# Moving small copies between engines and reordering two runs of matmuls in a cross-attention kernel

**Trace summary.** One profiled execution on the slowest core, in us unless ns is written; L12 is line 12 of the kernel. 1 busy time (PEld: TensorE's weight loads), 2 busy tenths in 40 slices (PEclk: granted clock), 3 DMA queues, 4 the chain that ended last, 5 costly groups with the idle time before them and its releaser, 6 DMA issues.

```text
span 49.4 us, 1372 instructions; the slowest of 8 cores (48.4 to 49.4 us)
## 1 busy us (share of the span) xinstructions
PE 43.3 (88%) x580; PEld 30.8 (62%) x580; DVE 29.5 (60%) x68; ACT 16.0 (32%) x29; POOL 8.2 (17%) x27
## 2 busy tenths in 40 slices
PE   1999999977989979999999999989999499999700
PEld 1999855575969634767583974673858298455200
DVE  0992000396081998126979719989979989800610
ACT  0090000779200003500244097498830614222000
POOL 4994000032070000000000000000005990000000
PEclk9999999999999999999999999999999999999999
DMA  0699999899999999996002148979750100000043
GB/s 0 93 271 217 251 244 308 313 336 235 326 340 332 345 303 332 373 381 257 25 0 63 17 130 217 132 152 94 58 144 2 29 4 13 0 0 0 0 157 109
DMA packets 3234, 8.15 MB, mean 165 GB/s; under 512 B 416, under 2 KB 1357, under 8 KB 3229
## 3 DMA queue, kind: packets, MB, share of 16 engines
q1 hardware_dynamic: 3085, 7.87, 57.2%
q10 hardware_dynamic: 144, 0.21, 1.5%
HBM read 7.49 MB, written 0.33 MB: 158 GB/s over the span
## 4 chain that ended last, share of the span: by engine, by line
PE 47%; DMA 27%; SPq 8%; DVE 6%; ACT 3%; issue 2%; ACTq 1%; DVEq 0%
DMA wks<-in_wks 27%; PE ps_s L450 6%; PE ps_p L331 5%; PE ps_p L338 5%; PE ps_s L355 4%; PE ps_o L429 4%; PE ps_p L281 4%; PE ps_t L419 4%; SPq L230 3%; PE ps_t L362 2%; DVE pT L715 2%; SPq L229 2%; PE ps_o L362 2%; PE ps_t L355 2%; DVE rz L710 2%; PE ps_o L326 2%
## 5 line engine op out<-in xcount | busy, mean ns | idle before, releaser
L456 PE MATMUL ps_s<-zeros 128*128 128x128 bf16 x44 | 4.7, 307 | 1.1 <-DVE zeros L737 1.1
L835 POOL COPY v_pad<-v_all 120x128 f32<-120x128 f32 (+1 forms) x6 | 1.4, 275 | 23.0 <-DMA v_all<-v_b 23.0
L456 PEld LDWEIGHTS ps_s<-zeros 128*128 128x128 bf16 x44 | 4.5, 147 | 1.1 <-DVE zeros L737 1.1
L261 PE MATMUL ps_o<-xq 128*128 128x320 f32 (+1 forms) x12 | 3.8, 453 | 0.0
L756 DVE COPY q_pad<-ps_o 128x128 f32<-128x128 f32 x2 | 0.5, 286 | 5.4 <-PE ps_o L261 5.4
L355 PE MATMUL ps_s<-kx,qs 32*128 32x128 f32 x48 | 3.5, 281 | 0.0
L735 DVE COPY wkh<-wk 128x256 f32<-128x256 f32 x4 | 2.3, 617 | 1.8 <-DMA wk<-in_wk 1.8
L664 DVE TENSOR_REDUCE q_pad<-ps_s 128x8 f32<-128x616 f32 (+1 forms) x4 | 2.4, 651 | 1.3 <-PE ps_o L355 1.3
L355 PEld LDWEIGHTS ps_s<-kx,qs 32*128 32x128 f32 x48 | 2.9, 186 | 0.5 <-issue 0.5
L829 POOL COPY wkh<-wk 128x256 f32<-128x256 f32 x2 | 1.5, 762 | 8.8 <-DMA wk<-in_wk 8.8
L419 PE MATMUL ps_t<-rz,spread_of 32*128 32x128 f32 x32 | 2.3, 282 | 0.7 <-DVE rz L710 0.7
(11 more groups left out here) (124 smaller groups left out, 99.0 us busy)
## 6 DMA issues: line engine op xcount, KB each, us to landing
wks<-in_wks SPq DMA_DIRECT2D x2, 640.0 KB, 11.9
wv<-in_wv SPq DMA_DIRECT2D x2, 640.0 KB, 14.6
wvs<-in_wvs SPq DMA_DIRECT2D x2, 640.0 KB, 16.5
wk<-in_wk SPq DMA_DIRECT2D x2, 384.0 KB, 8.9
xq<-in_xq SPq DMA_DIRECT2D x2, 288.0 KB, 4.2
cc<-in_cc SPq DMA_DIRECT2D x1, 512.0 KB, 6.5
wk<-in_wk SPq DMA_DIRECT2D x2, 256.0 KB, 7.5
wo<-in_wo SPq DMA_DIRECT2D x2, 160.0 KB
```

The source lines that it names most:

```text
L261: mm = nc.tensor.matmul(ps_o[:, b, 0:C], xq[k][:, b * S:(b + 1) * S], xq[k][:, T2:T2 + C], start=(k == 0), stop=(k == 1))
L456: nc.tensor.matmul(ps_s[:, 0, 0:128], zeros[:, :], zeros[:, :], start=True, stop=True)
```

**Old kernel.**

| what | measured |
|---|---|
| time, median of 3 runs | 50.73 us (50.7 to 52.37) |
| the profiled execution's own time | 51.12 us |
| its span, slowest core (all cores) | 49.4 us (48.4 to 49.4) |
| granted TensorE clock, all slices | full |
| TensorE / VectorE / ScalarE / GpSimd busy | 88% / 60% / 32% / 17% |
| largest piece of the chain that ended last | DMA of `wks`, 13.22 us, ends 18.49 us |
| ScalarE: end of the last exponential, start of the next work (L622) | 36.19 us, 38.69 us |
| ScalarE L622: end | 39.71 us |
| VectorE: end of `divide_last`; duration of `divide(0)` | 36.43 us; 1.20 us |
| TensorE: end of `small_sums`, of `sum_groups(1)`, of the transposes L385 | 36.63, 37.64, 38.65 us |
| DMA `v_pad<-v_small`: first issue starts, last large packets | 37.43 us, about 39.75 us |

**Reference program.**

```python
q = _heads(hidden_states @ to_q_w)                 # 16 x 128 x 320, 20 heads of 16
h_txt = _sdpa(q, _heads(ehs_txt @ to_k_w), _heads(ehs_txt @ to_v_w))
h_obj = _sdpa(q, _heads(ehs_obj @ to_k_object_w), _heads(ehs_obj @ to_v_object_w))
h_oth = _sdpa(q, _heads(ehs_oth @ to_k_others_w), _heads(ehs_oth @ to_v_others_w))
h_ip = _sdpa(q, _heads(ehs_ip @ to_k_ip_w), _heads(ehs_ip @ to_v_ip_w))
out = _merge(h_txt) + _merge(h_obj) + _merge(h_oth) + _merge(h_ip)
out = out @ to_out_w + to_out_b + residual         # to_out_w is 320 x 320
```

**Change tried.** VectorE gives the copies into `v_small` to ScalarE, where they stand behind the last exponential. GpSimd takes over one of ScalarE's rearrangements of weights, the first, and has a semaphore for it; VectorE rearranges its first weights ahead of two other copies. TensorE makes the first half of chunk 0's text keys ahead of the query transposes, and `output(0, 1)` ahead of `heads_of(1, 0)`.

```diff
@@ TensorE
             def wait_for_weights(g, k, c):
-                pe.wait_ge((wk_upper, wk_lower)[k // 2], 2 * g + c + 1)
-
-            def text_keys(c):
-                for k in range(KC):
+                if g == 0 and c == 0 and k == 0:
+                    pe.wait_ge(wk_first, 1)
+                else:
+                    pe.wait_ge((wk_upper, wk_lower)[k // 2], 2 * g + c + k // 2)
+
+            def text_keys(c, steps):
+                for k in steps:
...
             turn_groups()
+            pe.wait_ge(c_in, 16)
+            text_keys(0, range(2))
             for b in range(B):
                 pe.wait_ge(q_out[b], 1)
             turn_queries(0)
-
-            pe.wait_ge(c_in, 16)
-            for c in range(2):
-                text_keys(c)
+            text_keys(0, range(2, KC))
+            text_keys(1, range(KC))
...
             output(0, 0)
             pe.wait_ge(ot_out, 3)
+            output(0, 1)
             pe.wait_ge(p_norm, 4)
             heads_of(1, 0)
-            output(0, 1)
             pe.wait_ge(p_norm, 6)
             heads_of(1, 1)
@@ ScalarE
             def weights_in_heads(g):
                 act.wait_ge(w_k_half[g], 16)
-                for c in range(2):
+                for c in range(1 - g, 2):
...
             exponentials(3)
+            act.wait_ge(cleared, 1)
+            act.wait_ge(small_done, 1)
+            for to, of in in_slots(v_small, ps_p[0:B * TOK, 1, 0:C]):
+                copied = nc.scalar.activation(to, of, ACT.Copy)
+            copied.then_inc(small_out, 1)
             act.wait_ge(e_turned, 1)
@@ VectorE
+            weights_in_heads(0)
             dve.wait_ge(turned, 1)
             nc.vector.tensor_copy(spread_of[:, :, :].rearrange("p i k -> p (i k)"), ps_p[:, 1, :]).then_inc(ind_out, 1)
...
-            weights_in_heads(0)
             weights_in_heads(1)
...
             divide_last()
-            dve.wait_ge(cleared, 1)
-            dve.wait_ge(small_done, 1)
-            for to, of in in_slots(v_small, ps_p[0:B * TOK, 1, 0:C]):
-                copied = nc.vector.tensor_copy(to, of)
-            copied.then_inc(small_out, 1)
             divide(0)
             invert_sums(1)
@@ GpSimd
+            pool.wait_ge(w_k_half[0], 16)
+            to, of = in_heads(wkh[0], wk[0], 0, 0)
+            nc.gpsimd.tensor_copy(to, of).then_inc(wk_first, 1)
             for g in range(2):
                 pool.wait_ge(w_k[g], 16)
```

More of the change, by code:

```diff
@@ L153, in build @@
         turned, qs_out, ind_out = sem("turned"), [sem(f"qs_out{c}") for c in range(NC)], sem("ind_out")
-        wk_upper, wk_lower, wk_last = sem("wk_upper"), sem("wk_lower"), sem("wk_last")
+        wk_first, wk_upper, wk_lower, wk_last = (sem(n) for n in ("wk_first", "wk_upper", "wk_lower", "wk_last"))
         k_done, kx_out, ks_done, ks_out, k_small = (sem(n) for n in ("k_done", "kx_out", "ks_done", "ks_out", "k_small"))
```

**Predicted.** The prediction took the wks load to bound the front and the DMA of v_small to limit the heads' gain. It summed 50.73 - 0.6 - 0.35 = 49.8 us, with 80% between 49.3 and 50.5 us.

**After the run.** The kernel now needs 1.2% less time.

The changed kernel takes 50.3 us (median of 20 runs; before 50.97 us over as many). The ratio is 0.9881, with a 95% interval of 0.9859 to 0.9904: faster by 1.2%, about 0.6 us. Forecast were a gain of 0.95 us and a time of 49.8 us.

What follows compares the result with a forecast made beforehand.

Steps and rivals of the forecast that it cites:

- small copies: Copies into v_small moved to ScalarE: TensorE's 0.73 us gap before the second spread closes, heads then need v_small's DMA; 0.6 us.
- the tail: Reordered last outputs and heads: two head groups and two output pairs set together save up to 0.29 + 0.17 us; counted 0.35 us.
- the key stage: Text keys and shared weight rearrangements before 18.5 us: any gain or loss is swallowed by TensorE's wks load wait; counted zero.
- an eviction of heads: In the tail, ahead of the last outputs: may take back some of the reordering's saving, which was counted as 0.35 us.
- The forecast way to the other side: GpSimd copy and VectorE's early weight wait delay keys past the wks load by over 0.95 us: about 51.0 us; slower by over 2%: 0.06.

**Why the prediction was right in sign and range, and half wrong in its sum.**

**The main cause.** The kernel became 0.6 us faster (ratio 0.9881), and 0.50 us of that come from two places in the last quarter: with the small copies and the new order of the tail, but the key stage of before, the mean span of the eight cores fell from 48.73 to 48.22 us. With `output(0, 1)` moved ahead of `heads_of(1, 0)` and nothing else, it fell by 0.31 us and the time to 0.9909 of before. Moving the small copies from VectorE to ScalarE alone gave 0.22 us of mean span, too little for the time of the slowest core to resolve (ratio 0.999, 0.9956 to 1.0024). Each of these spans is good to about 0.1 us, and the traces give the two places about the same, 0.24 and 0.26 us.

**Small copies, forecast 0.6 us: the term was mis-sized.** The prediction took VectorE's copies out of the chain and let the 0.73 us gap close in which TensorE stood ahead of its second spread (the matmuls that spread the inverse sums over rows, which the heads follow); it did close. But it placed the end of the DMA that brings the small values to the heads near 39.80 us, where its last packets showed in the trace. What releases the heads is the semaphore behind them, and that came later, at 40.21 us by the semaphore events of the trace before (core 0). After the change 3.04 us pass from the end of the copies into `v_small` (35.97 us on core 1) to the first heads (39.01 us): 0.69 us for the first issue, 2.08 us until the second transfer has landed, the rest between. Laid on the trace before, where the copies ended at 37.33 us, the DMA would have let the heads go at 37.33 + 3.04 = 40.37 us, and they began at 40.56 us behind the spread. The slack was 0.19 us, not 0.76. With 0.06 us from the copies themselves (0.61 us on VectorE, 0.55 us on ScalarE) that nearly makes up the 0.26 us that the trace shows. The DMA view of core 1 after the change, 36 to 41 us in slices of 0.125 us, shows both transfers: the last data packet of the second starts in the slice that ends at 38.5 us (it is done at 38.55 us), and the chain has the transfer land at 38.87 us.

```profile
GB/s 0 0 0 0 0 0 0 0 0 0 0 82 21 62 0 0 41 41 62 21 0 0 0 0 0 0 0 0 0 0 0 131 0 0 0 0 0 0 0 0
```

The Trainium skill, on the page "DMA: Bandwidth & Descriptors", section "Why a DMA increments its semaphore by 16 and not by 1", says that each engine's last descriptor is the write to the semaphore, which lands only after that engine's data. The trace agrees: 0.32 us lie between the last data packet and the landing. Another 0.14 us pass until TensorE starts.

Part of this wait is the order of issue, since the second transfer is issued 0.73 us behind the first. With the second issued from ScalarE's queue instead, 3.42 us passed from the small sums to the heads and not 3.67, though the chain of that trace no longer names the DMA: the last transfer landed 0.32 us earlier, counted from the copies, and the heads still started 0.20 us behind it on every core. What the rest of the wait could be cut to was not tried. The time of that kernel (ratio 0.9878) did not show the gain.

**The tail, forecast 0.35 us: right in size, in part by luck.** Alone it gave 0.31 us. The forecast took up to 0.46 us for two groups of heads and two pairs of outputs set together, and 0.11 us off for an eviction of heads. The eviction took next to nothing, and the heads gave less. Two groups of heads in a row were forecast at 0.87 us, since the first two took that. Those stand behind matmuls of their own shape; behind outputs the two groups take 1.01 us. So one entry into the shape is saved and not two, 0.15 us (1.16 to 1.01) instead of 0.29. The outputs gave 0.19 us (1.46 to 1.27) instead of 0.17, and the last outputs took 0.03 us more. Inside the whole change the tail shows 0.24 us, as the first heads, now behind a wait, take 0.64 us instead of 0.57.

**The key stage, forecast zero because the loads swallow it: wrong as a reason, nearly right as a size.** This is the first text keys ahead of the query transposes, with the first weights rearranged on GpSimd. The prediction read one core, the slowest, where TensorE waited 0.34 us for the load of `wks`, and let that wait swallow any lead. Six of the eight cores waited for no such load, and changed alone this stage took 0.22 us off the mean span (ratio 0.9922), though one of the six, core 1, then ran into the load for 0.27 us. Within the whole change it added 0.06 us: the old wait for the queries, 0.37 us on core 0, has become a wait for the first rearranged weights, which was between nothing and 1.7 us, depending on core and execution. Where TensorE waited, the keys started 0.83 to 0.85 us after the first half of the key weights had landed (GpSimd's copy is 0.65 us of that); with the key stage changed alone, on most cores that moment came before TensorE was ready for the keys, and in the whole change run again it came after on all eight. That is one execution of each; why the load lands when it does is open.

**The sum.** Forecast were 0.6 + 0.35 + 0 = 0.95 us; the traces and the mean spans give 0.26 + 0.24 + 0.06 = 0.56 us, and the measured ratio 0.6 us of 50.97. Of the missing 0.39 us, 0.34 us are the small copies, that is the heads' wait for the DMA. The forecast 49.8 us was counted from a before of 50.73 us; over 20 runs it was 50.97 us, so 0.24 us of the 0.5 us between 49.8 and 50.3 us lie there. The forecast way to the other side, GpSimd's copy delaying the keys past all savings, came only in part: the wait for that copy is there, but the key stage as a whole did not make the kernel slower.

**What to carry to other kernels.**

When work is taken off the path ahead of a join, work out the release time of every other input of the join, and for a DMA count from the issue to the first instruction it releases, not to the last packet seen: here the second-latest input was ready 0.19 us ahead of the latest, so 0.73 us of idle time was worth 0.26 us. A short piece that a chain calls "issue" can hide such an input, so look there for the landing too. Count what a reordering of matmuls saves in changes of shape between neighbours (here 0.14 us to enter a run of head matmuls, some 0.1 us per run of outputs). And before a stage is written off as bound by a load, look at all cores: the one that the profile shows may be slow for that very reason.

**What was not expected of the hardware.**

VectorE's three multiplies in `divide_last` took 1.36 us on some cores and 1.54 us on others. The longer times fall where GpSimd copied values into `v_pad` meanwhile: 1.54 to 1.55 us on the three cores where the two overlap by over 1 us, 1.45 us on the two with some 0.45 us, 1.36 us on the three with 0.1 us or none. Timeline of VectorE after the change, core 3 and then core 4:

```profile
35.31 1.55 DVE L714 TENSOR_TENSOR prob<-prob,share 128x616 f32<-128x616 f32 x3
35.14 1.36 DVE L714 TENSOR_TENSOR prob<-prob,share 128x616 f32<-128x616 f32 x3
```

Timeline of GpSimd on the same two cores:

```profile
35.67 1.94 POOL L841 COPY v_pad<-v_all 120x128 f32<-120x128 f32 x6 [20.87 <-DMA v_all<-v_b]
36.41 0.71 POOL L841 COPY v_pad<-v_all 120x128 f32<-120x128 f32 x3 [22.36 <-DMA v_all<-v_b]
```

On core 3 the copies begin amid the multiplies, and the six take 1.94 us; on core 4 they begin almost at their end, and three take 0.71 us. On core 6, clear of the multiplies, six copies take 1.36 us. Both engines lose. The Trainium skill, on the page "Trainium Architecture — The Big Picture", section "What this means for kernel authors", says that VectorE and GpSimd contend for a shared pair of SBUF ports, under an exclusive lock. The trace agrees that they slow each other, by 0.19 us of 1.36 for VectorE; whether it is a lock no run here shows. What it costs the kernel no run here shows; after the change the heads stand 0.4 us for the DMA on all eight cores, whatever their multiplies took.
